# Two weight matrices of the last stage: loaded in small pieces, at other places

## The chip, the cores and the metric

The kernel runs on 8 cores of one Trainium2 chip. Each core computes two of 16 sequences and nothing is exchanged between them. The time is that of the slowest core, in device microseconds. Before the change it is 3331.06 us (median of three runs, 3330.82 to 3332.09).

## What is computed

A model of two layers, each an attention block and a feed-forward block, all in residual form `x = x + layernorm(block(layernorm(x)))`. The width is 1024, a sequence has 2048 rows.

```python
# --- layer 0 ---
x = x + ln(attn0(ln(x)))   # one head, softmax over tril(QK^T)/32
x = x + ln(ffn0(ln(x)))    # r * (relu(k)^2 @ W_v), with x mixed with the row before
# --- layer 1 ---
# attention, 16 heads of width 64, then the projection Wpost:
A = softmax(Q K^T / 8) V;  A = gelu(A);  P = A @ Wpost
x = x + ln(ln_in + P)      # ln_in = ln(x)
# feed-forward, weights are integers times 1/127:
h = silu(x @ w_gate.T) * (x @ w_up.T);  out = h @ w_down.T     # 1024 -> 3072 -> 1024
x = x + ln(out)
```

## The kernel before

Each core works through its 32 tiles of 128 rows (T = 0 to 31), in groups of four tiles (512 rows, G = 0 to 7). There are three programs one after the other: layer 0's attention (to about 570 us), then `PhaseA2` (layer 0's feed-forward block and layer 1's V, Q and K, to about 1360 us), then `PhaseB` (layer 1's attention, projection and feed-forward block, to the end).

**The last two groups of code around the change.** At the end of `PhaseA2.run`, for G = 7, the four V products (`v_tile`, with the weights `wv`) are followed by eight Q and K products (`qk(7, ...)`, L1039), each followed by five steps of layer 1's attention (`PB.steps(5)`). One attention job J (0 to 63) is one pair of heads for 512 queries and has eight steps. A step has four score products (L1178, L1180) for two tiles of 128 keys, two exponentials on ScalarE (`c_pt`, L95), and the products that weigh V (L1196) and add up (L1203). The inputs `c_q`, `c_k` and `c_v` of job J + 3 are loaded by SP (L1116 to L1118) when job J is finished, into a ring of three. At attention step 48, `PhaseB.run` calls `start` (L1128).

**What `start` does.** Every engine waits for all the others and for the stores on which the memory plan depends, since the buffers of `PhaseA2` are reused. Then POOL issues the load of the whole projection matrix `c_wp` (L1136) and six loads for the down matrix `c_wd` (L1141). Both are converted on the way: four bytes per element in HBM, two in SBUF. SP then issues three `c_x` tiles (L1273) and three pairs of gate and up weights `c_wg`, `c_wu` (L1285, L1286).

**After `start`.** With G = 0's attention complete, `gelu` and `again` run on ScalarE, and `w_post` makes the projection of four tiles (L1322, needs `c_wp`). A tile then goes through a chain: normalization statistics on DVE, a root on POOL (L151, L153, L160), a scaling on ScalarE, an addition on POOL (`c_x`, L1340), a store by SP (L1348), statistics again, a root (`c_pre`), a scaling into `c_h` on ScalarE and a transpose by DMA that SP issues (L1357). The next group's `c_x` tile is loaded behind it (L1273). `gate_up(0)` starts when all four transposes of the group have landed. It has 24 blocks of hidden columns. Each takes one `c_wg` and one `c_wu` of a ring of three, eight products into one bank (L1379) and eight into another (L1391), with attention steps between them. `down(0)` is the first to need `c_wd` (L1427); it starts after `gate_up(0)`, at 1655 us.

**What sets the order.** The program is written out in the order in which a Python program runs. `B.after(us, fn)` puts a piece of code into a list with a due time, and `B.tick(us)` moves a model clock on by an estimate of PE's time and runs what is due. This decides only the place of an instruction within its engine's list. An engine runs its list in order and waits only where the code has a `wait`. DMAs issued by POOL go to the queue q0 (software_dynamic), those of SP to q1 (hardware_dynamic), and both are served by the same 16 DMA engines.

Of the kernel before, what the change touches and what calls it, by code (L numbers as in the profile page):

```python
# [15 lines left out]
D = 1024  # L16
DC = 8
# [3 lines left out]
HC = 24  # L21
# [6 lines left out]
class Line:  # L28


    def __init__(self, nc, name, eng=None):
        self.name = name
        self.sem = nc.alloc_semaphore(name)
        self.n = 0
        self.e = eng
        self.seen = {}
# [84 lines left out]
class Norm:  # L121
# [41 lines left out]
    def run(self, src, ready):  # L163

        j, c, t = self.stats(src, ready)
        sc, bi, t = self.root(c, c(13), t)
        return j, sc, bi, t
# [462 lines left out]
class PhaseA2:  # L630
# [379 lines left out]
    def run(self, left, PB):  # L1010
        B, R = self.B, self.R
        self.pair_free = [[left["s"]], [left["s"]], left["v"]]
        self.pn_free = self.kh_free
        for q in (B.ACT, B.DVE, B.SP, B.POOL, B.PE):
            q.wait(left["sc"], left["s"])
        for G in range(8):
            for ti in range(4):
                self.f_tile(G, ti)
                if G == 0 and ti == 0:
                    B.after(2.0, lambda: self.mix(1, "k", 2.0))  # L1020
                if 1 <= G < 7:
                    B.weight_casts(4 * G - 4 + ti)
            if G < 7:
                self.mix(G + 1, "r", 2.3)
                for p in range(4):
                    self.keys(G + 1, p)
            if G == 7:
                PB.prefetch([self.kv_pe[31], self.r_pe[31]])
            for ti in range(4):
                self.v_tile(G, ti)  # L1030
                if G < 6:
                    B.after(1.0, lambda G=G, ti=ti: self.prep1(G + 2, ti))
            if G == 7:
                B.until(self.qk_red, (6, False, 3))
                B.pair_left = [list(q) for q in self.pair_free]
                B.pn_left, B.pt_left = self.pn_free, R.pt_free
                self.solo = True
                PB.steps(1)
                for k in range(8):  # L1039
                    self.qk(7, k < 4, k % 4)  # L1040
                    PB.steps(5)
                self.bound(1)
                break
            for p in range(4):
                self.qk(G, True, p)
                if p == 3 and G < 6:
                    B.until(self.tr1, 4 * G + 11)
                    self.mix(G + 2, "k", 2.2)
            for p in range(4):
                self.qk(G, False, p)  # L1050
            if G % 4 == 3:
                B.after(4.0, lambda s=G // 4: self.bound(s))


class PhaseB:
# [5 lines left out]
    def __init__(self, B, W, SCR):  # L1061
        self.B, self.W, self.SCR = B, W, SCR
        NK, NW = self.NK, self.NW
        B.off = B.w0
        self.wp = B.sb("c_wp", DC * D, BF16)
        self.qb = [B.sb(f"c_q{i}", TG, BF16) for i in range(NK)]
        self.sums = B.sb("c_sums", TG, F32)
        self.pvs = B.sb("c_pvs", TG, F32)
        self.rows = B.sb("c_rows", 256, F32)
        aa0 = B.sb("c_a0", DC * TG, BF16)  # L1070
        assert B.off <= B.w0 + 32 * KB
        B.off = B.w0 + 32 * KB
        wd0 = B.sb("c_wd0", 16 * D, BF16)
        self.kb = [B.sb(f"c_k{i}", S, BF16) for i in range(NK)]
        self.vb = [B.sb(f"c_v{i}", S, BF16) for i in range(NK)]
        self.pt = [B.sb(f"c_pt{i}", 1024, BF16) for i in range(4)]
        assert B.off == B.e0
        wd1 = B.sb("c_wd1", 8 * D, BF16)
        self.wd = [wd0, wd1]
        self.hh = B.sb("c_hh", HC * TG, BF16)  # L1080
        self.h3 = B.sb("c_h3", DC * TG, BF16)
        self.aa = [aa0, B.sb("c_a1", DC * TG, BF16)]
        self.wg = [B.sb(f"c_wg{i}", D, BF16) for i in range(NW)]
        self.wu = [B.sb(f"c_wu{i}", D, BF16) for i in range(NW)]
        self.xt = [B.sb(f"c_x{i}", D, F32) for i in range(3)]
        self.xz = [B.sb(f"c_z{i}", D, F32) for i in range(2)]
        self.ot = [B.sb(f"c_o{i}", D, F32) for i in range(3)]
        self.ht = [B.sb(f"c_h{i}", D, BF16) for i in range(2)]
        self.th = [B.sb(f"c_th{i}", TG, F32) for i in range(2)]
        self.pop = Norm(B, "c_pop", EPS)  # L1090
        self.pre = Norm(B, "c_pre", EPS)
        self.pof = Norm(B, "c_pof", SILU_EPS)
        self.kvq_ld = {}
        self.job_pe = {}
        self.a_tok = {}
        self.gel_tok = {}
        self.wpo_pe = {}
        self.early = None
        self.att_it = None
        self.n_att = 0  # L1100
# [26 lines left out]

    def start(self):  # L1128

        B, W = self.B, self.W  # L1130
        g = B.nc.gpsimd
        toks = [q.tok() for q in B.engines()] + [B.kvq_tok[(1, "v", 14)], B.kvq_tok[(1, "v", 15)]]
        toks += [B.kvq_tok[(1, False, 3, p)] for p in range(4)] + [self.x2_tok[T] for T in range(28, 32)]
        for q in (B.SP, B.POOL, B.ACT, B.DVE, B.PE):
            q.wait(*toks)
        self.t_wp = B.slot("dWp").dma(g.dma_start(  # L1136
            out=self.wp[:].rearrange("p (c d) -> p c d", d=D),
            in_=W["l1_wp"].rearrange("(c p) d -> p c d", p=128)))
        for c in range(6):
            dst, o = (self.wd[0], c * 4 * D) if c < 4 else (self.wd[1], (c - 4) * 4 * D)  # L1140
            self.t_wd = B.slot("dWd").dma(g.dma_start(out=dst[:, o: o + 4 * D],  # L1141
                                                      in_=W["f1_wd"][:, c * 4 * D:(c + 1) * 4 * D]))
        for ti in range(3):
            self.load_x2(0, ti)
        for hc in range(self.NW):
            self.load_w(0, hc)

    def steps(self, n):
        if self.att_it is None:
# [157 lines left out]
    def w_post(self, G, ti, nxt):  # L1307

        B = self.B
# [4 lines left out]
        ko, o, t_h2 = self.h2[T]  # L1314
        for half in range(2):
# [1 line left out]
                self.again(T + 1)  # L1317
            b, bank = self.ab_next()
            B.PE.wait(*self.ab_free[b])
            B.PE.wait(self.gel_tok[G], self.t_wp)  # L1320
            for fc in range(DC):
                ins = nc.tensor.matmul(bank, self.aa[G % 2][:, fc * TG + ti * 128: fc * TG + (ti + 1) * 128],  # L1322
                                       self.wp[:, fc * D + half * 512: fc * D + (half + 1) * 512],
# [89 lines left out]
    def down(self, G, ti):  # L1413
        B = self.B
        nc = B.nc
        T = 4 * G + ti
        s, i = divmod(T, NT)
        ko, o, t_of = self.take_o()
        self.load_x3(T)
        z = self.xz[T % 2]  # L1420
        for half in range(2):
            b, bank = self.ab_next()
            B.PE.wait(*self.ab_free[b])
            B.PE.wait(self.hh_tok[G * HC + HC - 1], self.t_wd)
            for hc in range(HC):
                wd, k = (self.wd[0], hc) if hc < 16 else (self.wd[1], hc - 16)
                ins = nc.tensor.matmul(bank, self.hh[:, hc * TG + ti * 128: hc * TG + (ti + 1) * 128],  # L1427
                                       wd[:, k * D + half * 512: k * D + (half + 1) * 512],
                                       start=(hc == 0), stop=(hc == HC - 1))
                if hc % 8 == 7 and hc < HC - 1:  # L1430
                    B.tick(8 * U)
                    yield 8 * U
            t = self.dn_pe[(G, ti)] = B.PE.inc(ins)
            B.ACT.wait(t, t_of)
            t = B.act(o[:, half * 512:(half + 1) * 512], bank, AF.Identity)
            self.ab_free[b] = [t]
            if half == 1:
                def stat():
                    j, sc, bi, t2 = self.pof.run(o, [t])

                    def apply():
                        B.ACT.wait(t2)
                        ta = self.pof.done[j] = B.act(o[:], o[:], AF.Identity, scale=sc, bias=bi)

                        def add():
                            B.POOL.wait(ta, self.z_tok[T])
                            tp = self.o_done[ko] = B.POOL.inc(nc.gpsimd.tensor_tensor(z[:], z[:], o[:], op=ALU.add))
                            B.SP.wait(tp)
                            self.z_done[T] = B.slot(f"dOut{T % 2}").dma(
                                nc.sync.dma_start(out=self.W["out"][s, i * 128:(i + 1) * 128, :], in_=z[:]))  # L1450

                        B.after(1.6, add)

                    B.after(3.8, apply)

                B.after(1.2, stat)
            B.tick(8 * U)
            yield 8 * U
# [143 lines left out]
```

How the kernel before makes its waits and increments, by code:

```python
    def wait(self, *toks):  # L38
        for t in toks:
            if t is None:
                continue
            src, val = t
            if val > self.seen.get(src.name, 0):
                self.e.wait_ge(src.sem, val)
                self.seen[src.name] = val
# [1 line left out]
    def inc(self, ins):  # L47
        ins.then_inc(self.sem, 1)
        self.n += 1
        return (self, self.n)
# [1 line left out]
    def dma(self, ins):  # L52
        ins.then_inc(self.sem, 16)
        self.n += 16
        return (self, self.n)
```

## Time and profile before

| | |
|---|---|
| median of three runs | 3331.06 us |
| profiled execution, slowest core (core 3) | span 3332.5 us (other cores 3320.1 to 3328.7); this is the only time that the page gives for it |
| PE busy | 3087.7 us, 93% |
| ScalarE (ACT) busy | 1853.7 us, 56% |
| DVE busy | 1565.9 us, 47% |
| POOL busy | 668.8 us, 20% |
| DMA queue q1 (SP) | 378.10 MB, 35.9% of 16 engines |
| DMA queue q0 (POOL) | 39.85 MB, 7.8% of 16 engines |

Busy shares are means over stages that are limited in different ways, so a change in one stage is read from that stage. The megabytes count what is written, so a transfer that converts from four to two bytes has read twice as much. `x8` at a row's end is a number of merged instructions. "to landing" is the time from the issue of a DMA to its completion. A packet is a piece of a transfer as a DMA engine handles it.

### The profile page before, as it was taken

How to read it: one execution, taken by the hardware profiler on the slowest of the kernel's cores; microseconds unless marked ns; L12 is line 12 of the kernel's file. 1: busy time of each engine (PE TensorE's matmuls, PEld its weight loads, DVE VectorE, ACT ScalarE, POOL GpSimd, SP SyncE). 2: the span in 40 equal slices, each digit the busy share in tenths (PEclk: the TensorE clock that was granted, in tenths of full speed). 3: DMA queues.
4: the chain of work that ended last, by engine and by line, in shares of the span. 5: the costliest groups of instructions: out<-in, count | busy, mean ns of one | idle time of the engine just before them, and what ended most of it. 6: DMA issues, size and time to landing. Idle time of an engine off the chain costs nothing.

```text
span 3332.5 us, 54668 instructions; the slowest of 8 cores (3320.1 to 3332.5 us)
## 1 busy us (share of the span) xinstructions
PE 3087.7 (93%) x19462; PEld 1214.9 (36%) x19462; DVE 1565.9 (47%) x2808; ACT 1853.7 (56%) x1948; POOL 668.8 (20%) x1157
## 2 busy tenths in 40 slices
PE   6899997999999998779999999999999999999988
PEld 3444443444444432213333333333333333333333
DVE  3455576655665533343444344344354354354332
ACT  2344433333333337876676676776776776776521
POOL 1244435322233220020030030030030030030111
PEclk9899998999999999979999999999999999999999
DMA  7344648343454431664444344344344353253242
GB/s 165 111 144 138 171 108 192 99 120 106 116 133 111 105 106 63 140 148 139 134 121 137 123 124 138 119 136 133 112 146 128 113 157 126 98 163 118 78 146 93
DMA packets 226906, 421.44 MB, mean 126 GB/s; under 512 B 84048, under 2 KB 108624, under 8 KB 225488
## 3 DMA queue, kind: packets, MB, share of 16 engines
q1 hardware_dynamic: 213936, 378.10, 35.9%
q0 software_dynamic: 12704, 39.85, 7.8%
q8 instruction: 161, 2.64, 0.3%
q14 instruction: 105, 0.86, 0.1%
HBM read 357.06 MB, written 104.86 MB: 139 GB/s over the span
## 4 chain that ended last, share of the span: by engine, by line
PE 73%; DVE 8%; ACT 7%; issue 5%; DMA 4%; POOL 2%; SPq 1%; DVEq 0%; ACTq 0%; POOLq 0%
PE ps L1379 11%; PE ps L1391 10%; PE ps L767 9%; PE ps L1427 8%; PE p_t L1196 7%; PE ps L760 6%; PE ps L1178 6%; ACT c_pt L95 4%; PE p_n L1203 4%; PE ps L523 3%; PE ps L366 2%; PE ps L1322 2%; PE p_n L464 2%; DMA c_v<-s_v 1%; DMA r_xa<-s_x 1%
## 5 line engine op out<-in xcount | busy, mean ns | idle before, releaser
L95 ACT ACTIVATE c_pt<-ps,negm 128x1024 bf16<-128x1024 f32 x1024 | 1075.1, 1115 | 225.8 <-PE ps L1180 224.4
L1178 PE MATMUL ps<-c_q,c_k 64*128 64x512 bf16 x1024 | 330.4, 386 | 94.9 <-ACT c_pt L95 79.2
L1379 PE MATMUL ps<-c_h,c_wg 128*128 128x512 bf16 x1536 | 367.5, 382 | 14.1 <-DMA c_h<-c_h 14.1
L1391 PE MATMUL ps<-c_h,c_wu 128*128 128x512 bf16 x1536 | 365.5, 381 | 0.0
L1427 PE MATMUL ps<-c_wd,c_hh 128*128 128x512 bf16 x1536 | 353.0, 383 | 6.8 <-DVE c_o L1328 4.6
L1180 PE MATMUL ps<-c_q,c_k 64*128 64x512 bf16 x1024 | 332.7, 388 | 0.0
L1196 PE MATMUL p_t<-c_pt,c_v 128*64 128x512 bf16 x2048 | 323.2, 396 | 2.2 <-DVE c_pvs L1214 1.9
L1385 DVE SCALAR_TENSOR_TENSOR c_th<-c_th,ps 128x512 f32<-128x512 f32 x192 | 132.1, 688 | 391.9 <-ACT c_th L95 391.9
L151 POOL TENSOR_SCALAR c_pof<-c_pof 128x1 f32<-128x1 f32 x32 | 6.6, 206 | 1358.4 <-DVE c_pof L144 1358.4
L95 ACT ACTIVATE c_th<-ps 128x512 f32<-128x512 f32 x192 | 114.7, 597 | 280.5 <-PE ps L1379 264.0
L1397 DVE TENSOR_TENSOR c_hh<-c_th,ps 128x512 bf16<-128x512 f32 x192 | 130.9, 682 | 211.7 <-PE ps L1391 207.2
L1427 PEld LDWEIGHTS ps<-c_wd,c_hh 128*128 128x128 bf16 x1536 | 142.9, 98 | 189.7 <-issue 34.1
L1379 PEld LDWEIGHTS ps<-c_h,c_wg 128*128 128x128 bf16 x1536 | 138.2, 98 | 199.9 <-issue 57.4
L1203 PE MATMUL p_n<-c_pt,ones 128*32 128x256 bf16 x4096 | 208.6, 281 | 0.0
L1391 PEld LDWEIGHTS ps<-c_h,c_wu 128*128 128x128 bf16 x1536 | 139.1, 98 | 179.1 <-issue 31.7
L1228 DVE COPY c_sums<-c_rows 32x256 f32<-32x256 f32 x512 | 177.2, 346 | 25.6 <-DVE c_th L1385 0.5
L1178 PEld LDWEIGHTS ps<-c_q,c_k 64*128 64x128 bf16 x1024 | 66.0, 94 | 327.7 <-issue 327.4
L1196 PEld LDWEIGHTS p_t<-c_pt,c_v 128*64 128x64 bf16 x2048 | 72.7, 108 | 200.1 <-issue 200.1
L1203 PEld LDWEIGHTS p_n<-c_pt,ones 128*32 128x32 bf16 x4096 | 62.3, 95 | 215.0 <-issue 215.0
L209 PE MATMUL p_t<-ident,r_h 128*128 128x128 bf16 x768 | 63.4, 230 | 81.3 <-ACT r_h L95 28.1
L141 DVE BATCH_NORM_STATS2 c_pof<-c_o 128x6 f32<-128x512 f32 x32 | 22.2, 694 | 233.4 <-ACT c_o L95 233.4
L767 PE MATMUL ps<-b_wv,b_h 128*128 128x512 bf16 x512 | 125.1, 409 | 1.9 <-DVE b_h L217 1.9
(208 smaller groups left out, 4366.0 us busy)
## 6 DMA issues: line engine op xcount, KB each, us to landing
c_wg<-s_wg SPq DMA_DIRECT2D x192, 256.0 KB, 2.8
c_wu<-s_wu SPq DMA_DIRECT2D x192, 256.0 KB, 3.1
s_x<-r_xt SPq DMA_DIRECT2D x64, 512.0 KB, 3.9
c_k<-s_k SPq DMA_DIRECT2D x64, 512.0 KB, 4.6
c_v<-s_v SPq DMA_DIRECT2D x64, 512.0 KB, 5.5
r_xa<-x SPq DMA_DIRECT2D x32, 512.0 KB, 5.4
r_xt<-x SPq DMA_DIRECT2D x32, 512.0 KB, 4.0
r_xa<-s_x SPq DMA_DIRECT2D x32, 512.0 KB, 5.0
```

The costliest lines, as they stand in the source:

```text
L95: return self.ACT.inc(self.nc.scalar.activation(*a, **k))
L760: ins = nc.tensor.matmul(out, w[:, dc * D + oc * 128: dc * D + (oc + 1) * 128], act[:, dc * TG:(dc + 1) * TG], start=(dc == 0), stop=(dc = ...
L767: ins = nc.tensor.matmul(out, act[:, dc * TG + ti * 128: dc * TG + (ti + 1) * 128], w[:, dc * D + half * 512: dc * D + (half + 1) * 512], ...
L1178: nc.tensor.matmul(bank[:, 0:512], k_[0:64, tc * 128:(tc + 1) * 128], q_[0:64, :], start=True, stop=True, tile_position=(0, 0))
L1180: t = PE.inc(nc.tensor.matmul(bank[:, 512:1024], k_[64:128, tc * 128:(tc + 1) * 128], q_[64:128, :], start=True, stop=True, tile_position= ...
L1196: nc.tensor.matmul(p_o[hd * 64:(hd + 1) * 64, :], v_[:, tc * 128 + hd * 64: tc * 128 + (hd + 1) * 64], p[:, hd * 512:(hd + 1) * 512], tile ...
L1203: ins = nc.tensor.matmul(p_l[qd * 32:(qd + 1) * 32, 0:256], B.ones[:, 0:32], p[:, qd * 256:(qd + 1) * 256], tile_position=(0, qd * 32), **fl)
L1228: DVE.inc(v.tensor_copy(self.sums[hd * 64 + r * 32: hd * 64 + r * 32 + 32, half * 256:(half + 1) * 256], src))
L1379: ins = nc.tensor.matmul(pA, self.wg[j][:, dc * 128:(dc + 1) * 128], self.h3[:, dc * TG:(dc + 1) * TG], start=(dc == 0), stop=(dc == DC - 1))
L1385: t1 = B.DVE.inc(nc.vector.scalar_tensor_tensor(th[:], th[:], 1.0, pA, op0=ALU.add, op1=ALU.mult))
L1391: ins = nc.tensor.matmul(pB, self.wu[j][:, dc * 128:(dc + 1) * 128], self.h3[:, dc * TG:(dc + 1) * TG], start=(dc == 0), stop=(dc == DC - 1))
L1427: ins = nc.tensor.matmul(bank, self.hh[:, hc * TG + ti * 128: hc * TG + (ti + 1) * 128], wd[:, k * D + half * 512: k * D + (half + 1) * 51 ...
```

## The change

The single load of `c_wp` becomes eight loads of 128 rows each. They are put into the list of due code behind the last V product, 5 us of model time apart, and POOL waits for the last V product (`v_pe[31]`), whose weights stood at the same place in memory. The six loads of `c_wd` become 24, put into the list at `start`, 20 us and then 7 us of model time apart. The products wait for the last piece of each matrix.

```diff
@@ PhaseA2.run, G == 7
                 self.solo = True
+                for c in range(DC):
+                    B.after(1.0 + 5.0 * c, lambda c=c: PB.load_wp(c, self.v_pe[31]))
                 PB.steps(1)
@@ PhaseB.start
-        self.t_wp = B.slot("dWp").dma(g.dma_start(
-            out=self.wp[:].rearrange("p (c d) -> p c d", d=D),
-            in_=W["l1_wp"].rearrange("(c p) d -> p c d", p=128)))
-        for c in range(6):
-            dst, o = (self.wd[0], c * 4 * D) if c < 4 else (self.wd[1], (c - 4) * 4 * D)
-            self.t_wd = B.slot("dWd").dma(g.dma_start(out=dst[:, o: o + 4 * D],
-                                                      in_=W["f1_wd"][:, c * 4 * D:(c + 1) * 4 * D]))
         for ti in range(3):
             self.load_x2(0, ti)
         for hc in range(self.NW):
             self.load_w(0, hc)
+        for c in range(HC):
+            B.after(20.0 + 7.0 * c, lambda c=c: self.load_wd(c))
+
+    def load_wp(self, c, free):
+        B = self.B
+        B.POOL.wait(free)
+        self.wp_tok[c] = B.slot("dWp").dma(B.nc.gpsimd.dma_start(
+            out=self.wp[:, c * D:(c + 1) * D], in_=self.W["l1_wp"][c * 128:(c + 1) * 128, :]))
+
+    def load_wd(self, c):
+        dst, o = (self.wd[0], c * D) if c < 16 else (self.wd[1], (c - 16) * D)
+        self.wd_tok[c] = self.B.slot("dWd").dma(self.B.nc.gpsimd.dma_start(
+            out=dst[:, o: o + D], in_=self.W["f1_wd"][:, c * D:(c + 1) * D]))
@@ w_post
-            B.PE.wait(self.gel_tok[G], self.t_wp)
+            B.PE.wait(self.gel_tok[G], B.until(self.wp_tok, DC - 1))
@@ down
-            B.PE.wait(self.hh_tok[G * HC + HC - 1], self.t_wd)
+            B.PE.wait(self.hh_tok[G * HC + HC - 1], B.until(self.wd_tok, HC - 1))
```

The instruction lists of PE, DVE, ScalarE and SP are the same as before in order and kind. Only POOL's differs. POOL's list at `start`, before: `b_nx` belongs to the bound of the second sequence's scores (the end of `PhaseA2`), and `c_pop` to the first projected tile.

```order
L986 TENSOR_TENSOR b_nx<-b_nx,mhalf 128x1 [waits sDVE]
L987 TENSOR_TENSOR b_nx<-b_nx,mhalf 128x1
L1136 DMA c_wp<-l_wp 128x8x1024 [waits sPE,sACT,sDVE,sPOOL,dQs2,dQs3,dQs0,dQs4,dX2s0,dX2s1,dX2s2,dX2s3]
L1141 DMA c_wd_119<-f_wd 128x4096 x4
L1141 DMA c_wd_130<-f_wd 128x4096 x2
L151 TENSOR_SCALAR c_pop<-c_pop 128x1 [waits sDVE]
L153 TENSOR_TENSOR c_pop<-c_pop,mhalf 128x1 [waits sPOOL]
L160 TENSOR_SCALAR c_pop<-c_pop 128x1 [waits sPOOL]
L1340 TENSOR_TENSOR c_x_140<-c_x_140,c_o_145 128x1024 [waits sACT]
```

The same place in the changed kernel:

```order
L1149 DMA c_wp<-l_wp 128x1024 [waits sPE]
L1149 DMA c_wp<-l_wp 128x1024 x7
L986 TENSOR_TENSOR b_nx<-b_nx,mhalf 128x1 [waits sDVE]
L987 TENSOR_TENSOR b_nx<-b_nx,mhalf 128x1
L1155 DMA c_wd_119<-f_wd 128x1024 [waits sPE,sACT,sDVE,sPOOL,dQs2,dQs3,dQs0,dQs4,dX2s0,dX2s1,dX2s2,dX2s3]
L1155 DMA c_wd_119<-f_wd 128x1024 x2
L151 TENSOR_SCALAR c_pop<-c_pop 128x1 [waits sDVE]
L153 TENSOR_TENSOR c_pop<-c_pop,mhalf 128x1 [waits sPOOL]
L160 TENSOR_SCALAR c_pop<-c_pop 128x1 [waits sPOOL]
L1155 DMA c_wd_119<-f_wd 128x1024
L1350 TENSOR_TENSOR c_x_140<-c_x_140,c_o_145 128x1024 [waits sACT]
```

The eight `c_wp` pieces stand together ahead of `b_nx`, with one wait, for PE. Three of the `c_wd` pieces stand at `start`, the fourth behind the first root of `c_pop`.

The second place is the end of the first four projected tiles and the start of `gate_up(0)`. `c_pre` is the root ahead of a tile's `c_h`, and the last three `c_pre` rows belong to tile 3, the last of the group. `c_pof` belongs to `down(0)`. Before:

```order
L1340 TENSOR_TENSOR c_x_142<-c_x_142,c_o_147 128x1024 [waits sACT]
L151 TENSOR_SCALAR c_pre<-c_pre 128x1 [waits sDVE]
L153 TENSOR_TENSOR c_pre<-c_pre,mhalf 128x1 [waits sPOOL]
L160 TENSOR_SCALAR c_pre<-c_pre 128x1 [waits sPOOL]
L1340 TENSOR_TENSOR c_x_140<-c_x_140,c_o_145 128x1024 [waits sACT]
L151 TENSOR_SCALAR c_pre<-c_pre 128x1 [waits sDVE]
L153 TENSOR_TENSOR c_pre<-c_pre,mhalf 128x1 [waits sPOOL]
L160 TENSOR_SCALAR c_pre<-c_pre 128x1 [waits sPOOL]
L151 TENSOR_SCALAR c_pof<-c_pof 128x1 [waits sDVE]
```

The same place in the changed kernel:

```order
L1350 TENSOR_TENSOR c_x_142<-c_x_142,c_o_147 128x1024 [waits sACT]
L1155 DMA c_wd_119<-f_wd 128x1024
L151 TENSOR_SCALAR c_pre<-c_pre 128x1 [waits sDVE]
L153 TENSOR_TENSOR c_pre<-c_pre,mhalf 128x1 [waits sPOOL]
L160 TENSOR_SCALAR c_pre<-c_pre 128x1 [waits sPOOL]
L1350 TENSOR_TENSOR c_x_140<-c_x_140,c_o_145 128x1024 [waits sACT]
L151 TENSOR_SCALAR c_pre<-c_pre 128x1 [waits sDVE]
L153 TENSOR_TENSOR c_pre<-c_pre,mhalf 128x1 [waits sPOOL]
L160 TENSOR_SCALAR c_pre<-c_pre 128x1 [waits sPOOL]
L1155 DMA c_wd_119<-f_wd 128x1024 x9
L1155 DMA c_wd_130<-f_wd 128x1024 x8
L151 TENSOR_SCALAR c_pof<-c_pof 128x1 [waits sDVE]
```

Seven pieces of `c_wd` stand ahead of tile 3's last root. The other 17 stand behind it in one block, with no wait and no other instruction of POOL between them, since POOL has no other work in `gate_up(0)`.

## Rows read from the trace of the kernel before

**Rows 1.** The page: busy time of each engine, share of the span, instructions.

```profile
PE 3087.7 (93%) x19462; PEld 1214.9 (36%) x19462; DVE 1565.9 (47%) x2808; ACT 1853.7 (56%) x1948; POOL 668.8 (20%) x1157
```

**Rows 2.** Waits of PE, 1230 to 1660 us: total, times, longest (us).

```profile
PE ps L1178 <- ACT c_pt L95: 44.8, 73, 7.5
PE ps L1178 <- DMA c_v<-s_v: 12.3, 1, 12.3
```

**Rows 3.** Timeline of POOL, 1190 to 1400 us: start, length, instruction.

```profile
1373.90 1.01 POOL L1136 DMA_DIRECT2D c_wp<-l_wp  x1 [13.70 <-issue]
1374.91 3.21 POOL L1141 DMA_DIRECT2D c_wd<-f_wd  x6
```

**Rows 4.** Chain that ended last, 1280 to 1700 us: start, length, what.

```profile
1380.49 38.91 DMA c_v<-s_v
...
1474.08 4.70 DMA c_x<-s_x
...
1502.93 3.15 DMA c_h<-c_h
```

**Rows 5.** DMA queues and issues, 1419 to 1442 us: packets, MB, share of time.

```profile
q0 software_dynamic: 457, 3.35, 84.7%
q1 hardware_dynamic: 461, 1.21, 16.4%
```

**Rows 6.** DMA queues, 552 to 568 us, beside small converting pieces.

```profile
q0 software_dynamic: 1030, 1.87, 75.3%
q1 hardware_dynamic: 1784, 1.32, 32.4%
...
s_v<-b_vs SPq DMA_DIRECT2D x2, 256.0 KB, 14.5
```

**Rows 7.** DMA queues and issues, 540 to 570 us.

```profile
q0 software_dynamic: 1698, 3.09, 70.3%
...
b_wk<-l_wk POOLq DMA_DIRECT2D x8, 256.0 KB, 9.8
```

**Rows 8.** Tile s_v, 600 to 1300 us: issue to landing (us).

```profile
DMA to landing us min/median/max: 2.6/3.1/8.6
```

**Rows 9.** Timeline of PE, 1395 to 1530 us; in brackets the idle time before.

```profile
1419.65 0.58 PE L1178 MATMUL ps<-c_q,c_k 64*128 64x512 bf16 x1 [12.34 <-DMA c_v<-s_v]
...
1506.22 3.57 PE L1379 MATMUL ps<-c_h,c_wg 128*128 128x512 bf16 x8 [5.08 <-DMA c_h<-c_h]
...
1510.64 0.62 PE L1196 MATMUL p_t<-c_pt,c_v 128*64 128x512 bf16 x4
```

**Rows 10.** Timeline of PE, 1504 to 1545 us.

```profile
1526.28 1.90 PE L1379 MATMUL ps<-c_h,c_wg 128*128 128x512 bf16 x8
```

**Rows 11.** Stretches: length, busy us of PE to POOL, clock, DMA share, GB/s.

```profile
1240.00:1280.00 40.00, 34.67 (x250) 11.91 (x250) 9.93 (x14) 25.24 (x25) 0.00 (x0) 0.96 0.18 59
1419.60:1428.70 9.10, 8.70 (x54) 1.94 (x56) 5.67 (x13) 6.71 (x7) 0.00 (x0) 0.50 1.02 192
1506.20:1545.00 38.80, 38.78 (x260) 13.05 (x261) 14.62 (x27) 24.29 (x26) 0.00 (x0) 0.94 0.37 119
```

**Rows 12.** Timeline of POOL, 1430 to 1700 us.

```profile
1466.79 0.19 POOL L151 TENSOR_SCALAR c_pre<-c_pre 128x1 f32<-128x1 f32 x1 [0.17 <-DVE c_pre L144]
...
1495.50 0.26 POOL L160 TENSOR_SCALAR c_pre<-c_pre 128x1 f32<-128x1 f32 x1 [0.17 <-POOL c_pre L153]
1675.89 0.19 POOL L151 TENSOR_SCALAR c_pof<-c_pof 128x1 f32<-128x1 f32 x1 [180.14 <-DVE c_pof L144]
```

**Rows 13.** Timeline of SP's queue, 1360 to 1530 us.

```profile
1497.87 0.36 SPq L1348 DMA_DIRECT2D s_x<-c_x  x1
...
1513.51 0.32 SPq L1285 DMA_DIRECT2D c_wg<-s_wg  x1
```

**Rows 14.** DMA packets, 1490 to 1520 us.

```profile
DMA packets 3629, 5.16 MB, mean 172 GB/s; under 512 B 2277, under 2 KB 2405, under 8 KB 3627
```

**Rows 15.** Waits of PE on core 7, 1230 to 1650 us.

```profile
PE ps L1178 <- DMA c_v<-s_v: 6.9, 1, 6.9
```

More of the change, by code:

```diff
@@ L1097, in __init__ @@
         self.wpo_pe = {}
+        self.wp_tok, self.wd_tok = {}, {}
         self.early = None
@@ L1128, in start @@
     def start(self):
-        B, W = self.B, self.W
-        g = B.nc.gpsimd
+        B = self.B
         toks = [q.tok() for q in B.engines()] + [B.kvq_tok[(1, "v", 14)], B.kvq_tok[(1, "v", 15)]]
@@ L1146, in start @@
             self.load_w(0, hc)
+        for c in range(HC):
+            B.after(20.0 + 7.0 * c, lambda c=c: self.load_wd(c))
+    def load_wp(self, c, free):
+        B = self.B
+        B.POOL.wait(free)
[5 more added lines that the diff above has]
+            out=dst[:, o: o + D], in_=self.W["f1_wd"][:, c * D:(c + 1) * D]))
     def steps(self, n):
```

## The prediction

> **What bounds the kernel now.** The page comes first: PE is busy 93% of the span [rows 1], so from `gate_up` on almost every microsecond of delay on PE reaches the end. The list of PE's waits around the change comes next [rows 2]. ScalarE's exponentials cost 44.8 us in 73 small waits, the normal pace of attention without other work. One single wait stands out: 12.3 us for `c_v`. POOL's timeline shows what ran just ahead of it: `c_wp` and the six `c_wd` pieces, all issued within 4.3 us from 1373.90 [rows 3]. The chain of waits then runs through that `c_v`, 38.91 us from issue to landing [rows 4]. The DMA queues say why: while both queues have work, the 16 engines are full, 84.7% on q0 and 16.4% on q1 [rows 5]. So the burst of converting loads starves SP's loads, and the change moves this burst. The question is where it lands.
>
> **The gain.** `start` now has three pieces of `c_wd` at its head, no `c_wp`. A small piece has the shape of a `b_wk` piece: q0 moved 3.09 MB in 70.3% of 30 us, 6.8 us per MB, so a 256 KB piece (0.262 MB) is 1.8 us of all engines [rows 7]. Three are 5.4 us instead of a backlog that held `c_v` for 38.9. SP's loads ahead of and in that job are 4.3 MB (three tiles of 512 KB, six of 256 KB, one job of 1.1 MB). At q1's 3.1 us per MB (16.4% of 23 us for 1.21 MB [rows 5]) or 3.9 (32.4% of 16 us for 1.32 MB, small rows among them [rows 6]) they take some 14 to 17 us. With the three pieces `c_v` would land near 1395 to 1400, ahead of 1407.3, where PE began to wait [rows 9]. I take the whole 12.3 us. On core 7 the same wait is 6.9 us [rows 15], but the time is the slowest core's, so 6.9 is only the small end. Behind the wait PE runs 9.1 us at clock 0.50, its level of 1.2 GHz [rows 11]. ScalarE, which sets the pace there, is busy 6.71 of 9.10, so between 0 and 2.4 us go with it; I take 1.5. Gain: 13.8 (6.9 to 14.7).
>
> **The `c_wp` pieces.** They wait for one thing, the last V product, and then go out together: 8 x 1.8 = 14.3 us of DMA, 21 us if q1 takes its third. In 1240 to 1280 the engines are busy 0.18 [rows 11], and PE waits for no DMA in this stretch (rows 2 hold its only one). The last `s_v` store may land late as in rows 6, but its buffer comes up again only after five others of the ring. Behind the pieces on POOL stands only `b_nx`, at the end of the eight Q and K products. Cost 0. If the cover failed, the next job's `c_v` would be late, which has two jobs of slack. Above: 2; below: 0, as nobody needs `c_wp` before `start`.
>
> **The `c_wd` pieces 4 to 7.** Each stands between POOL's roots. In before, tile 0's `c_pre` root starts 0.17 us behind the instruction ahead of it [rows 12]; an issue is 0.54 us (3.21 us for six) [rows 3]. One on the path: +0.6. The next `c_x` load, 4.70 us on the chain [rows 4], shares the engines with one piece's 1.8 us: +1.4. Together 2.0 (0 to 4.5: two issues and two pieces).
>
> **The block of 17.** This is the term that decides. POOL runs its list in order, and behind tile 3's last root (1495.50 in before) it has nothing until 1675.89 [rows 12]. The due times spread nothing: all 17 go out in 17 x 0.54 = 9.2 us, and need 17 x 1.8 = 30.4 us of DMA. ScalarE only then makes tile 3's `c_h`; its transpose is issued 7.4 us behind the root and lands 3.15 us later [rows 4]. PE waits for exactly this one, 5.08 us in before [rows 9]. In 1490 to 1520 two transposes stand among 2277 small packets [rows 14]; less 16 for the completions of each of ten DMAs, one has about 1060. The `s_v` stores are alike: 256 KB in 1024 rows of 256 bytes. Alone they land in 3.1 us [rows 8], as the transpose does. Beside a block of `b_wk` pieces they took 14.5 us [rows 6]. That is +11.4, and I take it, since size, row length, converting pieces and the 512 KB store issued 5 us ahead (here at 1497.87 [rows 13]) all match. Bounds: +1 if it gets turns that cost it little (below), +22 if it lands only when the block has ended (about 1498 + 30.4 = 1528 against 1506.1). A gain is excluded, for nothing of the transpose starts sooner than the rest.
>
> How the two queues share can be counted. At 1419 to 1442 q0 had 457 packets and q1 461, one for one; at 552 to 568, 1030 against 1784 [rows 5, 6]. A q0 packet of a small piece is 0.753 x 16 us x 16 / 1030 = 0.19 us. One for one, 1060/16 = 66 packets wait 66 x 0.19 = 12.4 us; at 1.73 for one, 7.2 us. Both frame the 11.4.
>
> The Trainium skill (DMA: Bandwidth & Descriptors, Queues, rings and completion order) says that an engine goes round its queues packet by packet, a packet being some 9 to 17 descriptors. Rows 5 agree on the turns. If 13 of the transpose's pieces went in one turn, 5 turns of 0.19 us would cost it about 1 us, and the sum would be 12.7 us lower. Against this stand the 14.5 us of rows 6.
>
> Then the clock. In before, the wait of 5.08 us is followed by half speed from 1506.22 to 1510.64 (eight products in 3.57 us, later 1.90) [rows 9, 10]: 2.2 us lost, all on PE. Behind a wait of 12.34 us the half speed lasted 9.1 us [rows 11], worth 4.5 us where PE never rests. The new wait is 16.5 us: +2.3 (0 to 3).
>
> Last, the weight pairs. The fourth pair is issued at 1513.51 [rows 13] and needed at 1526.28 [rows 10], 12.8 us of slack. Beside the block a pair has 256 packets of 2 KB, 16 per engine, each 0.19 plus its own 0.10: 4.7 us. Behind a job's `c_q`, `c_k`, `c_v` (24 per engine, 0.35 each) it would be 8.4 + 4.7 + 2 = 15 us. So at most one or two pairs come late, each by some 2 us: +2 (0 to 8). Without the block the engines are busy only 0.37 here [rows 11]. `down(0)` needs `c_wd` at 1655, 100 us after it has landed: 0.
>
> **The sum.** -13.8 + 2.0 + 11.4 + 2.3 + 2.0 = +3.9 us. The profiled execution has a span of 3332.5 and no other time; it would be 3336.4. The median of the runs shown is 1.4 lower, 3331.06, so the time is 3335.0 us. A difference of 0.2% (6.7 us) is what a measurement of this kernel can tell from none: below 3324.4 is faster, above 3337.7 slower.
>
> **Rivals.**
>
> *The transpose slips through.* It pays 1 to 3 us and PE's wait stays near 7 us: -13.8 + 2 + 2 + 0 + 1 = -8.8, 3322. For it: q1's 1784 packets against q0's 1030 in rows 6 show that small packets can be served faster than one for one, and a transpose reads and writes within the core's memory while `s_v` writes to HBM. Against it: 14.5 us. The rule of whole packets in the Trainium skill (same page and section), read with 13 pieces a turn, gives this result.
>
> *The transpose waits for the whole block.* Slower than before: +22 instead of 11.4, and the pairs then have free engines (0): -13.8 + 2 + 22 + 2.3 = +12.5, 3343.6. It decides once the transpose lands more than 14 us late. For it: 13 pieces, over 20 us of DMA, are queued ahead when it is issued; the `b_wk` pieces, at 9.8 us to landing [rows 7], never had more than five or six. Against it: the turns counted in rows 5.
>
> *The pairs come late again and again.* As forecast, but 6 us more for waits on `c_wg` and `c_wu`: +10, 3341. For it: three kinds of loads stand in one queue with a third of the engines. Against it: the block ends some 25 us after `gate_up` starts, about four blocks of hidden columns.
>
> That the change doesn't do what it says is part of the forecast: the 24 pieces aren't spread.
>
> **How the numbers follow.** Forecast 0.46 (its own range 3329 to 3341), slipping through 0.24, the whole block 0.14, late pairs 0.16. Faster needs the first rival; what of it stays under 6.7 us is made up by the forecast's low end: 0.24. The forecast's terms spread by about 5 us, so a tenth of it lies above 3337.7; slower is 0.14 + 0.16 + 0.05 = 0.35, same 0.41. The range reaches to both sides: 3320 to 3347.
>
> **What would show it.** The wait for `c_v` near 1407 gone, and the clock at 1.00 behind it; `c_wp` landed before 1280. POOL's timeline with 17 issues in a row from about 1483 on (the places move by the gain). Tile 3's `c_h` landing in 12 to 16 us instead of 3.15, PE's wait ahead of the first L1379 at 16 us instead of 5.08, and half clock for some 9 us. Waits on `c_wu` in the first five blocks of 0 to 4 us. PE's busy time unchanged but for the clock. Wrong would be: a `c_h` landing below 6 or above 20 us, a `c_v` that is still late, or waits on weights over 6 us in total.

## The result and the profile after

The changed kernel is slower by 0.25%: ratio 1.0025, 95% interval 1.0015 to 1.0035, which is 8.3 us (5.0 to 11.7) on 3331. The medians of all 21 executions of each are 3340.0 us and 3333.6 us. Some executions ran with one die or both at a lower clock: they are left out of the ratio, and where the profile caught one (e1 and e4 below), the stretches are means of the four cores of the other die. The profiled execution has a span of 3344.6 us on its slowest core, core 0.

A span alone misleads here. The first attention product of layer 1 starts between 1235 and 1246 us on the eight cores before, and between 1226 and 1246 us now. The stretches behind it are steady, so everything below is read in them: **A** from the first attention product (L1178) to the first projection product (L1322), **B** from there to the first gate product (L1379), **C** to the first down product (L1427), **D** to the end. Each number is the mean of eight cores of one profiled execution.

| us | A | B | C | D | sum |
|---|---|---|---|---|---|
| before | 201.6 | 56.5 | 149.0 | 1678.0 | 2085.1 |
| changed | 189.3 | 77.9 | 148.6 | 1677.7 | 2093.5 |
| difference | -12.3 | +21.4 | -0.4 | -0.3 | +8.4 |

A gain of 12.3 us and a loss of 21.4 us, some 80 us apart, and 0.7 us in C and D make the 8.4 us. The waits of PE on core 0, 1230 to 1660 us, show both (before: [rows 2]):

```profile
PE ps L1188 <- ACT c_pt L95: 47.2, 76, 7.5
PE ps L1389 <- DMA c_h<-c_h: 28.7, 1, 28.7
```

The wait for `c_v` is gone, and the wait for `c_h`, 5.08 us in [rows 9], has become 28.7 us. POOL's timeline on the same core shows the block as it was written: the last root, then 17 issues without a gap (before, the same root at 1495.50 is followed by nothing [rows 12]).

```profile
1483.02 0.26 POOL L160 TENSOR_SCALAR c_pre<-c_pre 128x1 f32<-128x1 f32 x1 [0.18 <-POOL c_pre L153]
1483.43 9.10 POOL L1155 DMA_DIRECT2D c_wd<-f_wd  x17
```

SP's queue at that time. The row at 1483.28 is the transpose of tile 2, the one at 1491.05 that of tile 3.

```profile
1483.28 1.24 SPq L1367 DMA_TRANSPOSE c_h<-c_h  x1
1489.91 0.32 SPq L1283 DMA_DIRECT2D c_x<-s_x  x1
1490.35 0.60 SPq L1358 DMA_DIRECT2D s_x<-c_x  x1
1491.05 1.87 SPq L1367 DMA_TRANSPOSE c_h<-c_h  x1
```

The chain that ended last runs through the second of them, 26.14 us from issue to landing against 3.15 [rows 4]. Ahead of it stands the store of tile 2, which SP awaits before it goes on.

```profile
1475.35 14.17 DMA s_x<-c_x
...
1491.05 26.14 DMA c_h<-c_h
1517.32 3.57 PE ps L1389 x8
```

The DMA queues on core 0 from 1505 to 1515 us, and then on core 3 from 1475 to 1485 us (packets, MB, share of 16 engines), while tile 3's transpose is under way on each:

```profile
q0 software_dynamic: 850, 1.54, 95.3%
q1 hardware_dynamic: 849, 0.22, 17.6%
```

```profile
q0 software_dynamic: 987, 1.80, 94.9%
q1 hardware_dynamic: 985, 0.26, 18.4%
```

850 packets to 849, and 987 to 985: the counts are those of an engine that takes one packet from each queue in turn. The single packets show the turns themselves. On core 3 from 1480.0 to 1480.4 us, 16 packets of the transpose (256 bytes each) start in every 0.180 us, one for each of the 16 engines. So do 16 packets of `c_wd`, and the same pattern of starting times comes again 0.180 us later. In the 10 us q1 moved 0.22 and 0.26 MB, where q0 moved 1.54 and 1.80 MB.

### The profile page after: what moved, and what is told of

The parts are those of the page before. It is cut to its first block, busy times and chain, and to the rows that moved or that the text cites. A ratio compares the mean times of both kernels' runs of the same rounds, so it can differ in the third digit from the quotient of the medians.

```text
span 3344.6 us, 54694 instructions; the slowest of 8 cores (3313.3 to 3344.6 us)
## 1 busy us (share of the span) xinstructions
PE 3087.2 (92%) x19462; PEld 1215.7 (36%) x19462; DVE 1566.1 (47%) x2808; ACT 1853.8 (55%) x1948; POOL 685.1 (20%) x1182
## 4 chain that ended last, share of the span: by engine, by line
PE 73%; DVE 8%; ACT 7%; issue 5%; DMA 5%; POOL 2%; SPq 0%; DVEq 0%; POOLq 0%; ACTq 0%; another core or an unknown queue 0%
PE ps L1389 11%; PE ps L1401 10%; PE ps L767 9%; PE ps L1437 9%; PE p_t L1206 7%; PE ps L760 6%; PE ps L1188 6%; ACT c_pt L95 5%; PE p_n L1213 4%; PE ps L523 3%; PE ps L366 2%; PE ps L1332 2%; PE p_n L464 2%; DMA c_h<-c_h 2%; DMA r_xa<-s_x 1%
## 5 line engine op out<-in xcount | busy, mean ns | idle before, releaser
L141 DVE BATCH_NORM_STATS2 c_pof<-c_o 128x6 f32<-128x512 f32 x32 | 22.2, 694 | 233.7 <-ACT c_o L95 233.7
```

## The experiments

Each run is read from the profile of one execution, so a net effect is given as the sum of the four stretches (2085.1 us before). Only e4 was also timed in rounds against the kernel before.

**Only the projection matrix moved (e1).**

```diff
 # against the changed kernel, in start
+        for c in range(6):          # six loads of 1 MB, as before
+            ...
-        for c in range(HC):
-            B.after(20.0 + 7.0 * c, lambda c=c: self.load_wd(c))
```

> Only the projection matrix moves (eight pieces beside the last Q and K products); the down matrix is loaded at start in six pieces of 1 MB as before. Read by stretches, mean of the eight cores: A, from the first attention product to the first projection product (before 201.6 us, changed kernel 189.3), and B, from there to the first gate product (56.5 and 77.9). Theory: the six pieces alone are 43 us of DMA and outlast the load of c_v, so c_v still lands 35 to 39 us after its issue; PE waits 8 to 12 us, A 198 to 202, B 56 to 57. Moving the projection matrix is worth almost nothing. Rival (what counts is the amount of converted bytes in the burst): a quarter less burst, c_v some 10 us sooner, the wait 2 us, A 191 to 192.

The theory and its rival were both wrong. As means of cores 0 to 3, A is 209.1, B 56.8, C 148.9, and the sum is 2092.6 (2085.8 on the same cores before). The wait for `c_v` grew (core 3):

```profile
PE ps L1192 <- DMA c_v<-s_v: 17.8, 1, 17.8
PE ps L1393 <- DMA c_h<-c_h: 5.2, 1, 5.2
```

The queues on core 3 in 20 us that begin 6 us after POOL's first issue at `start`, first here (1369 to 1389 us), then before (1380 to 1400 us):

```profile
q0 software_dynamic: 411, 2.97, 87.4%
q1 hardware_dynamic: 409, 0.92, 14.5%
```

```profile
q0 software_dynamic: 1033, 2.16, 70.1%
q1 hardware_dynamic: 1033, 1.96, 33.2%
```

Without the projection matrix in front, q0 holds only the long rows of the down matrix from the start. They are 7.2 KB per packet on average here and take 0.874 x 20 x 16 / 411 = 0.68 us each. SP got 409 turns beside 411, and 0.92 MB went through. Before, the projection matrix's packets of 2 KB went first, and SP got 1033 turns and 1.96 MB in the same length of time. Fewer converted bytes, but a longer wait: it is the time that the other queue's packets take that sets SP's pace. My theory counted the time of the burst (43 us) and took the share of the queues as fixed. Moving the projection matrix alone isn't worth nothing, it costs 7 us.

**Only the down matrix spread (e2).**

```diff
 # against the changed kernel
-                for c in range(DC):
-                    B.after(1.0 + 5.0 * c, lambda c=c: PB.load_wp(c, self.v_pe[31]))
 # in start
+        t = B.slot("dWp").dma(...)   # the whole matrix in one load, as before
```

> Only the down matrix is spread as in the changed kernel; the projection matrix is loaded at start in one DMA as before. Theory: at start there are then 19 us of converting work and 13.6 us of SP's loads, together 33 us from 1375, so c_v lands at about the time at which it is needed: wait 0 to 3 us, A 189 to 192. The block of 17 pieces is unchanged: c_h of tile 3 lands in 16 to 27 us, B 72 to 84. Rival (the gain comes from moving the projection matrix): A 198 or more.

All as expected: A 189.6, B 74.3, C 148.8, sum 2090.7. The longest wait for `c_v` on any core is 1.2 us. So the whole gain of A comes from the down matrix having left `start`; moving the projection matrix is worth 0.3 us. B is 3.6 us below the changed kernel's because only one core, instead of five, has the long landing of tile 3 that is described below.

**The block behind tile 3's transpose (e3).**

```diff
 # in start: seven pieces as in the changed kernel
-        for c in range(HC):
+        for c in range(7):
 # gate_up, ahead of the loop
+        if G == 0:
+            B.POOL.wait(B.until(self.tr_tok, 3))
+            for c in range(7, HC):
+                self.load_wd(c)
```

> The block of 17 pieces waits until the transpose of tile 3 has landed; all else as in the changed kernel. Theory: nothing of the block runs beside the transposes, c_h of tile 3 lands in 3 to 4 us, B 57 to 59, and the stretch C from the first gate product to the first down product stays near 149 us, with 0 to 4 us for late weight pairs. Rival of the prediction (the block delays the weight pairs again and again): C 153 to 157. Rival (B's growth comes from pieces 4 to 7, not from the block): B stays above 70.

A 189.3, B 58.1, C 155.7, sum 2081.4, which is 3.7 less than before. B is as expected, so its growth came from the block beside the transposes. C was expected at 149 to 153, and here the rival on weight pairs is true: C is 6.7 us longer. On core 3 it is one wait for `c_wu`:

```profile
PE ps L1393 <- DMA c_wu<-s_wu: 5.5, 1, 5.5
PE ps L1393 <- DMA c_h<-c_h: 5.0, 1, 5.0
```

**The pieces really paced (e4).**

```diff
 # in start: no piece. gate_up, behind the up products of each block
+            if G == 0 and hc < 23:
+                B.POOL.wait(self.gu_pe[n])
+                if hc == 0:
+                    self.load_wd(0)
+                self.load_wd(hc + 1)
```

> The 24 pieces of the down matrix are really paced: POOL waits for the up products of the block of hidden columns before it issues the next piece, one per 6 us during gate_up(0) (two at the first). Projection matrix as in the changed kernel. Theory: A 189, B 56 to 57, C 149: 11 to 13 us faster than before, ratio 0.9960 to 0.9970. Rival (each piece delays the weight pair beside it): C 151 to 155, 6 to 10 us faster. Rival (the rest of the span gives the gain back): A, B and C as said but no faster time.

Faster than both kernels: ratio to before 0.9961 (0.9942 to 0.9981), about 13 us (6 to 19). It rests on three executions. As means of cores 4 to 7, A is 189.2, B 56.1, C 148.5 and the sum 2071.1, 14.0 less than before. All is as the theory had it, and none of the rivals came true. POOL's timeline on core 5 shows the pieces 5.0 to 6.5 us apart, and PE has its old 5 us wait and no new one:

```profile
1474.21 0.26 POOL L160 TENSOR_SCALAR c_pre<-c_pre 128x1 f32<-128x1 f32 x1 [0.18 <-POOL c_pre L153]
1493.27 1.17 POOL L1153 DMA_DIRECT2D c_wd<-f_wd  x2 [18.79 <-PE ps L1188]
1499.77 0.53 POOL L1153 DMA_DIRECT2D c_wd<-f_wd  x1 [5.34 <-PE ps L1188]
1504.76 0.53 POOL L1153 DMA_DIRECT2D c_wd<-f_wd  x1 [4.45 <-PE ps L1188]
```

```profile
PE ps L1186 <- ACT c_pt L95: 44.3, 75, 7.5
PE ps L1387 <- DMA c_h<-c_h: 5.0, 1, 5.0
```

B here against B of e3, 56.1 against 58.1, also gives the price of the pieces 4 to 7 between POOL's roots: 2.0 us (1.6 against the 56.5 of before).

**Without DMA transposes (n0, n1).** The four following kernels make the transposes of `c_h` on PE (eight per tile, into one of the two free banks, then a copy by DVE). They need 14 us more in D, so the sums are read against n0 only.

```diff
-                        B.SP.wait(th, self.gu_pe.get(G * HC - 1))
-                        self.tr_tok[T] = B.slot(...).dma(nc.sync.dma_start_transpose(out=dst, in_=h[:]))
+                        def flip():
+                            bb = self.ab_next()[0] if self.cur is None else 1 - self.cur
+                            ...
+                            self.tr_tok[T] = transpose_tile(B, h, bk, dst, [th, *self.ab_free[bb]], None, [])[1]
+                        B.after(2.2, flip)
```

> The kernel before, with the DMA transposes of c_h replaced by eight PE transposes per tile into one of the two free banks and a copy by DVE. It is the ground that n1 to n3 are read against. Stretches as before: A (first attention product to first projection product), B (to the first gate product), C (to the first down product). Theory: A 201 to 203 with the wait of 7 to 13 us for c_v, since no transpose stands in A; B 55 to 62; C 149.

A 201.9, B 53.4, C 146.8, D 1692.3, with waits of 8.3 to 13.3 us for `c_v`. A is as expected. B and C come out 2 us below what was expected, and the runs don't show why.

> The changed kernel (block of 17 pieces behind the last root and all) with PE transposes as in n0. Theory (the 21 us of B come from the turns that the DMA transposes of tiles 2 and 3 must wait for): with no transpose in SP's queue the block costs B nothing, B within 3 us of n0 (pieces 4 to 7 cost 1 to 2), and the block now runs beside the first weight pairs, C 149 to 157 as in the run with the block behind the transposes; A 189. Rival (the block delays the tiles' chain by other ways: POOL's issues, stores, loads of x): B 10 us or more above n0.

A 189.4, B 52.6, C 154.6, sum 2088.5 against n0's 2094.5, all as expected. The same block at the same place costs B nothing once no transpose stands in SP's queue. It then runs beside the weight pairs, and C pays 7.8 us. PE's waits on core 5:

```profile
PE ps L1188 <- ACT c_pt L95: 41.0, 76, 7.5
PE ps L1396 <- DMA c_wu<-s_wu: 5.2, 1, 5.2
```

**The same bytes at `start` in small pieces (n2), and in half rows (n3).**

```diff
 # against n0, in start
-        for c in range(6):           # 128 rows of 4096 columns each
-            ...
+        for c in range(HC):          # n2: 128 rows of 1024 columns
+            self.load_wd(c)          # n3: 128 rows of 2 x 512 columns
```

> As n0 in place and bytes (projection and down matrix both at start), but the down matrix in 24 pieces of 256 KB, whose packets take 0.19 us, instead of six of 1 MB, whose packets take 0.68 us. Theory (packet by packet in turn): SP's loads get a third or more of the engines throughout, 4.3 MB in 13.6 / 0.36 = 38 us from 1375, so c_v lands near 1411 to 1413: wait 0 to 6 us instead of 12, A 189 to 196. Rival (it is the amount of converted bytes ahead that counts): wait 10 to 13 us, A 200 to 203.

> As n2, but each of the 24 pieces takes half of the columns of two row blocks: runs of 1 KB in SBUF, packets of about 0.10 us. Theory (packet by packet in turn): a turn of q0 costs half as much, SP's loads get half of the engines while the down matrix is moved, c_v lands 5 us or more sooner than in n2 and PE does not wait for it, A 189 to 190. Rival (bytes or time are shared): landing as in n2 within 2 us.

n2: A 190.5; five cores wait 0.9 to 2.9 us for `c_v`, three don't wait. n3: A 189.2, no core waits. The place and the bytes are those of n0, where the wait is 8.3 to 13.3 us; only the packets are shorter. The queues on core 3 in 10 us that begin some 26 us after POOL's first issue, while the down matrix is moved and both queues have work: n0 (1389 to 1399 us), n2 (1394 to 1404 us), n3 (1396 to 1406 us).

```profile
q0 software_dynamic: 180, 1.34, 77.8%
q1 hardware_dynamic: 180, 0.66, 22.2%
```

```profile
q0 software_dynamic: 516, 0.95, 62.8%
q1 hardware_dynamic: 516, 1.41, 43.1%
```

```profile
q1 hardware_dynamic: 656, 1.95, 60.4%
q0 software_dynamic: 656, 0.64, 44.5%
```

Three lengths of q0's packets, and each time the same number of turns. A packet of q0 takes 0.778 x 10 x 16 / 180 = 0.69 us in n0, 0.19 us in n2 and 0.11 us in n3, and SP moves 0.66, 1.41 and 1.95 MB.

`c_v` lands 38.7 us after its issue in n0, 27.7 in n2 and 25.8 in n3 (means of eight cores). So n3's expectation of 5 us or more sooner than n2 missed: it is 1.9 us, within the 2 us of the rival. The counts above still speak against a sharing by bytes or time. The two kernels differ only once the projection matrix has been moved, in the last eight microseconds or so before this `c_v` lands; the next job's `c_v` lands in 22.2 us in n2 and 18.0 us in n3.

Not run: the block behind tile 2's transpose alone, half rows or small pieces at `start` beside the DMA transposes, and e4 with the projection matrix left at `start`. What follows on tile 2 rests on the traces of the changed kernel and of e2.

## Why the prediction was right, and where it was off

The time of 3339.3 us (3331.06 and the 8.3 of the ratio) lies in the stated range of 3320 to 3347, but that range holds all four stories of the prediction, from -8.8 to +12.5 us, so this alone says little. By the prediction's own line at 3337.7 the change is slower, for which it gave 0.35, less than the 0.41 for no difference; the low end of the interval, 5.0 us, is on the other side of that line.

**The gain** was put at 13.8 us and is 12.3, all in A. The waits for `c_v` that it removed have a mean of 11.2 us over the eight cores; the other 1.1 I put down to the half clock behind them. I had worked it out from core 3, where A fell by 14.4 (203.5 to 189.1).

**The `c_wp` pieces** cost nothing, as said. On core 0 they go out in 4.4 us and land before 1267; PE is as busy in this stretch as before [rows 11].

```profile
L1149 POOL DMA_DIRECT2D c_wp<-l_wp x8: 540/540/654, 1246.6 to 1250.5; - x8
...
DMA to landing us min/median/max: 5.1/10.7/15.7
```

```profile
1240.00:1280.00 40.00, 34.85 (x248) 11.84 (x248) 9.39 (x13) 24.80 (x25) 4.38 (x8) 0.94 0.51 106
1380.00:1420.00 40.00, 31.83 (x318) 9.67 (x318) 14.30 (x36) 39.72 (x40) 0.00 (x0) 1.00 0.56 161
1485.00:1517.20 32.20, 2.88 (x30) 0.87 (x30) 0.27 (x1) 5.35 (x6) 7.53 (x15) 0.59 1.14 181
```

The last column but two is PE's clock, here 1.00 for 1380 to 1420, where the wait used to be, and 0.59 in the new wait.

**The `c_wd` pieces 4 to 7** were put at 2.0 us and cost 2.0 (e3 against e4; 1.6 against before).

**The block and the transposes** is the term that was mis-sized. I took +11.4 us. The landings of tile 3 are 26.1, 25.1, 25.4, 16.4, 18.1, 18.7, 24.2 and 27.1 us on cores 0 to 7, mean 22.6, which is +19.5. Together with the 2.0 this is B's +21.4. By my own test, no landing above 20 us, the term failed on five cores.

The single packets of the traces say which part of it was wrong. A transpose has 1024 packets of 256 bytes. In before, on core 3, the first packet of tile 3's starts 1.1 us after the issue, and the 1024 take 1.5 us. In the changed kernel the 1024 take 11.1 us on core 3 and 13.2 to 14.2 on the others, mean 13.4. That is +11.9, and here the mechanism and its size were right: one turn of q0 for each turn of the transpose. What I put at nothing is the time until the first packet starts: 4.2 to 4.6 us on cores 3, 4 and 5, and 10.1 to 12.5 on the other five, mean 8.6, which is +7.5.

This time goes to what stands ahead in the same queue and has to take turns with the block too. The transpose of tile 2 is issued within 0.2 us of the block's first piece (1483.28 and 1483.43 above), and needs its own 1024 turns. Behind it come a load and a store of 512 KB. The trace shows two kinds of cores. Where tile 2 landed in 7.3 to 7.9 us (cores 3, 4, 5), it was out of the way within 1 us of tile 3's issue, and tile 3 landed in 16.4 to 18.7. Where it took 12.6 to 15.2 (cores 0, 1, 2, 6, 7), it ended 5 to 8 us after tile 3's issue, and tile 3 took 24.2 to 27.1. In e2 the same: seven cores have 6.2 to 8.6 us for tile 2 and 18.2 to 19.6 for tile 3, and core 4 has 16.1 and 26.3. The time is that of the slowest core, and the three slowest of this profile (0, 1, 7) are of the second kind. Why a core falls into it stays open: q0's packets took longer there at the start of the block (core 0, 1485 to 1490: 179 packets in 71.3% of the engines' time, 0.32 us each; core 3 at the same place, 1465 to 1470: 307 in 93.2%, 0.24 us each).

The analogy that I drew (`s_v` beside `b_wk`, [rows 6]) matched in size and rows, but there q1 had 1784 turns to 1030, as q0 was not always full. While tile 3's transpose was served q0 was always at work (94.9% and 95.3% of the engines' time above). The rival in which the transpose waits for the whole block comes nearer in size (+22 us) than my +11.4, but its mechanism is out: on core 3 the transpose landed at 1486.7, and q0 moved pieces of the block until 1497; on core 0 it landed at 1517.2, and q0 was at work until 1524.9.

The Trainium skill (DMA: Bandwidth & Descriptors, Queues, rings and completion order) has engines go round the queues packet by packet, which 850 to 849 bears out. Its typical packet of 9 to 17 descriptors is not what these transfers show, if a descriptor is one row: on core 3 an engine takes one row of 256 bytes and one of 2 KB in every 0.180 us. My reading of it in the prediction was also one-sided. It put 13 rows into a turn of the transpose and one into a turn of the block; with 13 in both the page's rule gives the same shares as one for one.

**The clock** was put at +2.3 us and cost nothing. After 28.68 us of idle PE runs its first eight products in 3.57 us and is at full speed by the next eight, exactly as after 5.08 us [rows 9]; from 1521.8 us on the granted clock is 1.00 (second fence below). I had taken the longer half speed from the stretch behind `c_v`, 9.1 us at clock 0.50 after a wait of 12.34 us, where ScalarE sets the pace, and put it down to the length of the wait.

```profile
1517.32 3.57 PE L1389 MATMUL ps<-c_h,c_wg 128*128 128x512 bf16 x8 [28.68 <-DMA c_h<-c_h]
...
1522.45 1.90 PE L1401 MATMUL ps<-c_h,c_wu 128*128 128x512 bf16 x8
```

```profile
1521.80:1556.10 34.30, 34.30 (x249) 11.79 (x246) 14.68 (x27) 23.47 (x25) 0.00 (x0) 1.00 0.41 120
```

**The weight pairs** were put at +2.0 and cost nothing: C is 148.6. The longer wait let most of the block pass before `gate_up` began: on core 0 `gate_up` starts at 1517.3 and the block ends at 1524.9. With the block moved behind the wait, it cost 6.7 us (e3); without the DMA transposes it cost 7.8 us (n1). So the rival's 6 us on top of 2 was the right size, but for a case in which PE doesn't wait for the transpose.

The sum of the prediction was +3.9, that of the traces is -12.3 + 2.0 + 19.5 + 0 - 0.4 - 0.3 = +8.5. The transpose was 8.1 too low and the gain 1.5 too large, the clock and the pairs 4.7 too high, which hid half of the error; that they did is luck. That the due times spread nothing was the step that decided the sign.

## What to carry to other kernels

A due time in the program's order spaces nothing on the chip: an engine that has no other work and nothing to wait for issues its DMAs back to back (17 in 9.10 us). To spread transfers, let the issuing engine wait for something that happens at the wanted pace; here one wait per block turned +0.25% into -0.39%. When two queues share the DMA engines, count packets, not bytes: a transfer of many short rows waits one packet of the other queue for each of its own, so keep long converting loads away from transposes, or cut their rows short (shown here for the loads of `c_v`, not for a transpose).

## What the runs showed of the hardware that was not expected

- Two busy queues get packet for packet the same number of turns (180 to 180, 411 to 409, 516 to 516, 656 to 656, 850 to 849, 1033 to 1033), with q0's packets at 0.69 us (n0) or 0.11 us (n3) and q1's at 0.03 us (transpose) or more.
- Taking 2 MB of short packets out of a burst made another queue's load later, from a wait of 11.2 us (mean of eight cores) to 19.1 us (mean of cores 0 to 3), because the long packets came first.
- After 28.7 us of idle PE regained full speed as soon as after 5.1 us.
